# One ring of seven PSUM banks in a causal attention stage, and value products between the scores

## What was changed

The banks of scores, far blocks, relative products, turned weights, near transposes, spread maxima and outputs turned back become one tile of seven banks, taken in the order in which TensorE uses them. Each bank has a semaphore for "full" and one for "read"; a table gives each use its bank and its count. The value products keep their own bank. In TensorE's step the near transposes move from behind the scores to the front, and the value products from behind them to the middle row of scores and far blocks. On VectorE and ScalarE the copy of the near transposes moves to the front of the step as well; ScalarE's spread copy comes behind the first far exponential, and VectorE's ahead of the combination.

```diff
+    BANKS = 7
+    def ring_uses(n, valid):
+        m, j, jw = n - LAGS["turn"], pair_at(n, "relate", valid), pair_at(n, "turn_w", valid)
+        spread, back = group_at(n, "spread", valid), group_at(n, "turn_o", valid)
+        chunks, fars = chunks_at(n, valid), fars_at(n, valid)
+        uses = [("relate", j)] * (j is not None) + [("turn_w", jw)] * (jw is not None) + [("turn", m)] * valid(m)
+        for c in range(max(1, chunks, len(fars))):
+            uses += [("score", n, c)] * (c < chunks)
+            uses += [("far",) + fars[c][:2]] if c < len(fars) else []
+            if c == 0:
+                uses += [("spread", spread)] * (spread is not None) + [("turn_o", back)] * (back is not None)
+        return uses
+    def ring_table(steps, valid, start):
+        uses = [use for n in steps for use in ring_uses(n, valid)]
+        return {use: ((start + x) % BANKS, (start + x) // BANKS + 1) for x, use in enumerate(uses)}
...
-        ps_rw = s.ps("ps_rw", [P, 2, MAX_REL])
-        ps_s = s.ps("ps_s", [P, S_BANKS, GROUP])
-        ps_f = s.ps("ps_f", [P, F_BANKS, GROUP])
-        ps_p = s.ps("ps_p", [P, GROUP])
+        ps = s.ps("ps", [P, BANKS, GROUP])
         ps_o = s.ps("ps_o", [P, GROUP])
...
+            def bank_free(bank, count):
+                if not isinstance(count, int) or count > 1:
+                    pe.wait_ge(bank_read[bank], count - 1)
...
             def spread_max(t, g):
-                pe.wait_ge(turned_out, units(t, 4 * g + 2 + LAGS["spread"] - LAGS["turn"]))
+                bank, count = ring(t, "spread", g)
+                bank_free(bank, count)
...
-            def turn_near(t, m, n, valid):
+            def turn_near(t, m):
                 blocks = min(m % UNITS_HEAD + 1, 3)
                 pe.wait_ge(expd[m % SLOTS], use(t, m))
-                spread, turned_back = group_at(n, "spread", valid), group_at(n, "turn_o", valid)
-                if spread is not None:
-                    pe.wait_ge(spread_out, groups(t, spread))
-                elif turned_back is not None:
-                    pe.wait_ge(o_summed, groups(t, turned_back))
-                elif valid(m - 1):
-                    pe.wait_ge(turned_out, units(t, m - 1))
+                bank, count = ring(t, "turn", m)
+                bank_free(bank, count)
...
             # TensorE's step
+                if valid(m):
+                    turn_near(t, m)
+                rows = max(1, chunks, len(fars))
+                for c in range(rows):
+                    if c < chunks:
                         score_chunk(t, n, c)
                     if c < len(fars):
                         far_block(t, *fars[c])
-                    if c == (steps_here - 1) * SHARED_AT // 4:
+                    if c == 0:
...
-                for what in weighs:
-                    weigh(t, *what, valid)
-                if valid(m):
-                    turn_near(t, m, n, valid)
-                for what in first_weighs:
-                    weigh(t, *what, valid)
+                    if c == (rows - 1) // 2:
+                        for what in weighs:
+                            weigh(t, *what, valid)
...
             # VectorE's step
+                if valid(m) and n % UNITS_HEAD in VECTOR_TURNED:
+                    copy_turned(dve, nc.vector.tensor_copy, t, m, valid)
                 for c in range(max(4, chunks)):
...
-                if valid(m) and n % UNITS_HEAD in VECTOR_TURNED:
-                    copy_turned(dve, nc.vector.tensor_copy, t, m, valid)
...
             # ScalarE's step
                 m = n - LAGS["turn"]
                 if valid(m) and n % UNITS_HEAD not in VECTOR_TURNED:
                     copy_turned(act, copy, t, m, valid)
+                fars = fars_at(n, valid)
+                for c in range(max(1, len(fars))):
...
```

More of the change, by code:

```diff
@@ L1285, in group_at, with fars_at, chunks_at, ring @@
         return m // 4 if m % 4 == 3 and valid(m) else None
+    def fars_at(n, valid):
+        for part in range(4):
+            g = group_at(n, "far", valid, part)
+            if g is not None:
+                return [(g, b, q0) for b, q0 in quarter(far_blocks(g % GPH), part)]
+        return []
+    def chunks_at(n, valid):
+        return len(far_chunks(n % UNITS_HEAD)) + 1 if n >= 0 and valid(n) else 0
+    BANKS = 7
[13 more added lines that the diff above has]
+        return {use: ((start + x) % BANKS, (start + x) // BANKS + 1) for x, use in enumerate(uses)}
+    ring_first = ring_table(range(-LEAD, UNITS), lambda m: m >= 0, 0)
+    ring_body = ring_table(range(UNITS), lambda m: True, len(ring_first))
+    BANK_USES = len(ring_body) // BANKS
+    assert len(ring_body) == BANK_USES * BANKS
+    ring_last = ring_table(range(UNITS + TAIL), lambda m: m < UNITS, len(ring_first) + (turns - 2) * len(ring_body))
+    PERIOD = {"relate": PAIRS, "turn_w": PAIRS, "turn": UNITS, "score": UNITS, "far": GROUPS, "spread": GROUPS, "turn_o": GROUPS}
+    def ring(t, what, at, *piece):
+        key, earlier = (what, at, *piece), (what, at + PERIOD[what], *piece)
+        if isinstance(t, int) and t == 0:
+            return ring_first[key]
+        if isinstance(t, int) and key in ring_last:
+            return ring_last[key]
+        bank, use = ring_body[key if key in ring_body else earlier]
+        return bank, t * BANK_USES + (use - BANK_USES * (1 if key in ring_body else 2))
     with Stage(nc, name) as s:
@@ L1350, in copy_turned @@
             blocks = min(i + 1, 3)
+            bank, count = ring(t, "turn", m)
             group_read(engine, t, g, valid)
-            engine.wait_ge(turned, units(t, m))
+            engine.wait_ge(bank_full[bank], count)
             b0 = PT_AT[g % GPH] + i + 1 - blocks
-            copy(pt[:, b0:b0 + blocks, (i % 4) * P:(i % 4 + 1) * P], ps_p[:, 0:blocks * P].rearrange("p (b q) -> p b q", q=P))\
-                .then_inc(turned_out, 1)
+            copy(pt[:, b0:b0 + blocks, (i % 4) * P:(i % 4 + 1) * P], ps[:, bank, 0:blocks * P].rearrange("p (b q) -> p b q", q=P))\
+                .then_inc(bank_read[bank], 1)
         def copy_w(engine, copy, t, j, valid):
@@ L1360, in copy_w @@
             group_read(engine, t, g, valid)
-            engine.wait_ge(w_turned[j % PAIR_SLOTS], pair_use(t, j))
+            bank, count = ring(t, "turn_w", j)
+            engine.wait_ge(bank_full[bank], count)
             copy(wt[:, g % GPH, :, (j % 2) * 2 * P:(j % 2 + 1) * 2 * P].rearrange("p k (u q) -> p u k q", u=2),
-                 ps_rw[:, :, :].rearrange("p u (k q) -> p u k q", k=2)).then_inc(w_out, 1)
+                 ps[:, bank, :].rearrange("p (u k q) -> p u k q", u=2, k=2)).then_inc(bank_read[bank], 1)
         def copy_spread(engine, copy, t, g):
-            engine.wait_ge(spread_done, groups(t, g))
+            bank, count = ring(t, "spread", g)
+            engine.wait_ge(bank_full[bank], count)
             gi = g % GPH
-            copy(qs[MAX_ROW:ROWS, head_of(g), gi * GROUP:(gi + 1) * GROUP], ps_p[MAX_ROW:ROWS, :]).then_inc(spread_out, 1)
+            copy(qs[MAX_ROW:ROWS, head_of(g), gi * GROUP:(gi + 1) * GROUP], ps[MAX_ROW:ROWS, bank, :])\
+                .then_inc(bank_read[bank], 1)
         def copy_o(engine, copy, t, g):
@@ L1430, in store_r @@
                     reused = not (first and j < PAIR_SLOTS)
-                    wait_both((r_out[sl], cnt[c + 1]), *[(bias_loaded[sl], cnt16[c])] * reused)
+                    bank, count = ring(t, "relate", j)
+                    wait_both((bank_read[bank], count), *[(bias_loaded[sl], cnt16[c])] * reused)
                     sp.dma_start(bias_rows[sl, :, :, P:P + MAX_REL], r_sb[:, sl, :, :]).then_inc(r_stored[sl], 16)
@@ L1496, in turn @@
                                 for b in (4 * (GPH - 1) - 1, 4 * (GPH - 1)):
-                                    bank, place = far_at[k * GPH + GPH - 1, b]
-                                    over.append((far_done[bank], (t - 1 if prev else t) * F_USES[bank] + (place + 1)))
+                                    bank, count = ring(t, "far", k * GPH + GPH - 1 - (GROUPS if prev else 0), b)
+                                    over.append((bank_full[bank], count))
                                 wait_both(*over)
@@ L1552, in score_chunk @@
                 far = far_chunks(i)
-                bank, count = score_bank(t, m, c)
+                bank, count = ring(t, "score", m, c)
                 if c < len(far):
-                    dve.wait_ge(scored[bank], count)
-                    nc.vector.tensor_reduce(top[:, m % 2, c:c + 1], ps_s[:, bank, 0:far[c][1]], AX.X, ALU.max)\
-                        .then_inc(score_out[bank], 1)
+                    dve.wait_ge(bank_full[bank], count)
+                    nc.vector.tensor_reduce(top[:, m % 2, c:c + 1], ps[:, bank, 0:far[c][1]], AX.X, ALU.max)\
+                        .then_inc(bank_read[bank], 1)
                     return
@@ L1561, in score_chunk @@
                 if valid(before):
-                    dve.wait_ge(turned, units(t, before))
```

(109 more changed lines are left out.)

77 lines of the change are left out of this document (23 added, 54 removed).

## The computation

```python
scores = jnp.einsum('bhqd,bhkd->bhqk', Q, K) / SCALE
idx = _rel_idx(s)                       # clip(k - q, -256, 256) + 256
scores = scores + jnp.einsum('bhqd,qkd->bhqk', Q, pek[idx]) / SCALE
scores = jnp.where(causal[None, None], scores, -jnp.inf)
attn = jax.nn.softmax(scores, axis=-1)
out = jnp.einsum('bhqk,bhkd->bhqd', attn, V)
out = out + jnp.einsum('bhqk,qkd->bhqd', attn, pev[idx])
```

## Baseline

| | us |
|---|---|
| time, median of 3 runs | 3189.51 (3189.05 to 3190.66) |
| profiled execution, its own time | 3190.95 |
| its span | 3189.2 |
| TensorE busy (matmul) | 2598.3 (81%) |
| VectorE busy | 1785.8 (56%) |
| ScalarE busy | 1562.6 (49%) |
| DMA moved | 498.84 MB, 156 GB/s |

### Its profile

The page is one execution under the profiler, slowest core; times in us unless marked ns, Lnnn a source line. Parts: engine busy times, 40 slices in busy tenths (PEclk is TensorE's granted clock), DMA queues, the critical chain, the costliest instruction groups (busy, mean ns, idle before and its releaser), DMA issues. The chain is left out here.

```text
span 3189.2 us, 57166 instructions
## 1 busy us (share of the span) xinstructions
PE 2598.3 (81%) x17253; PEld 1414.3 (44%) x17316; DVE 1785.8 (56%) x5645; ACT 1562.6 (49%) x3228; POOL 105.8 (3%) x110
## 2 busy tenths in 40 slices
PE   7477676999793887888888888888888878869998
PEld 4244354666552433333333333333333333337776
DVE  6366565222173776676676667667667666722222
ACT  3255454333242665565566556565556556533332
POOL 3200000000031000000000000000000000000000
PEclk9788787999896999999999899999999999989999
DMA  6887875311164776776676676676767667651110
GB/s 186 167 102 115 104 115 98 94 40 46 44 193 147 220 217 200 214 208 206 198 219 201 183 220 202 200 212 203 211 192 225 193 197 226 195 143 34 40 26 20
DMA packets 471980, 498.84 MB, mean 156 GB/s; under 512 B 114996, under 2 KB 431848, under 8 KB 471784
## 3 DMA queue, kind: packets, MB, share of 16 engines
q1 hardware_dynamic: 471784, 496.63, 58.4%
HBM read 276.27 MB, written 220.21 MB: 156 GB/s over the span
## 5 line engine op out<-in xcount | busy, mean ns | idle before, releaser
L1556 DVE TENSOR_REDUCE ca_top<-ca_ps_s 128x1 f32<-128x512 f32 (+3 forms) x896 | 503.9, 585 | 211.6 <-PE ca_ps_s L1736 207.9
L1736 PE MATMUL ca_ps_s<-ca_ks,ca_qs 96*128 96x512 bf16 (+3 forms) x1408 | 428.4, 345 | 93.3 <-DVE ca_top L1556 77.6
L1667 ACT ACTIVATE ca_pt<-ca_ps_f 128x512 f32<-128x512 f32 (+3 forms) x896 | 432.1, 521 | 114.9 <-PE ca_ps_f L1772 111.0
L1808 PE MATMUL ca_ps_o<-ca_pt,ca_vh 128*17 128x512 f32 (+3 forms) x2560 | 374.0, 564 | 0.0
L1751 PE MATMUL ca_ps_p<-ca_ident,ca_p 128*128 128x128 f32 x1440 | 279.5, 302 | 113.5 <-ACT ca_qs L1641 82.2
L1751 PEld LDWEIGHTS ca_ps_p<-ca_ident,ca_p 128*128 128x128 f32 x1440 | 160.7, 146 | 426.1 <-issue 297.3
L1772 PE MATMUL ca_ps_f<-ca_qs,ca_ks 99*128 99x512 bf16 (+3 forms) x896 | 300.6, 356 | 51.2 <-ACT ca_pt L1667 47.8
L1681 ACT ACTIVATE ca_p<-ca_p,ca_negtop 128x384 f32<-128x384 f32 (+2 forms) x512 | 301.4, 589 | 18.7 <-DVE ca_negtop L1576 18.7
L1641 ACT ACTIVATE ca_pt<-ca_ps_p 128x384 f32<-128x384 f32 x256 | 125.6, 490 | 358.5 <-PE ca_ps_p L1751 358.1
L1571 DVE CUSTOM_DVE_ANT_0 ca_p<-ca_ps_s,ca_bias 128x384 f32<-128x384 f32 (+2 forms) x512 | 271.0, 529 | 44.7 <-issue 44.2
L1641 ACT ACTIVATE ca_r_sb<-ca_ps_rw 128x512 f32<-128x512 f32 x256 | 151.6, 592 | 212.1 <-PE ca_ps_rw L1709 209.4
(11 more groups left out here) (208 smaller groups left out, 3804.6 us busy)
## 6 DMA issues: line engine op xcount, KB each, us to landing
ca_bias<-bias_rows SPq DMA_DIRECT2D x256, 384.0 KB, 4.3
prob_rows<-ca_p SPq DMA_DIRECT2D x256, 384.0 KB, 4.4
bias_rows<-ca_r_sb SPq DMA_DIRECT2D x256, 256.0 KB, 4.0
ca_w<-prob_rows SPq DMA_DIRECT2D x256, 256.0 KB, 4.0
wa_ks<-qk_a SPq DMA_DIRECT2D x48, 288.0 KB, 19.1
qk_a<-pa_parts SPq DMA_DIRECT2D x32, 384.0 KB, 2.6
wa_qs<-qk_a SPq DMA_DIRECT2D x48, 256.0 KB, 17.1
qk_b<-pb_parts SPq DMA_DIRECT2D x32, 384.0 KB, 2.7
```

The lines of the kernel that those rows point to most:

```text
L1556: nc.vector.tensor_reduce(top[:, m % 2, c:c + 1], ps_s[:, bank, 0:far[c][1]], AX.X, ALU.max)\
L1667: nc.scalar.activation(pt[:, PT_AT[g % GPH] + b, q0:GROUP], ps_f[:, bank, q0:GROUP], ACT.Exp)\
L1736: nc.tensor.matmul(ps_s[:, bank, 0:keys], qs[0:STACK, k, i * P:(i + 1) * P], ks[0:STACK, k, k0:k0 + keys], start=True, stop=True).then_inc ...
L1808: done = nc.tensor.matmul(ps_o[ct * CT:ct * CT + DV, q0:GROUP], left, right[:, q0:GROUP], start=n < tiles, stop=n >= len(parts) - tiles, s ...
```

## Measured

Change in run time: -4.7%.

The changed kernel takes 3037.09 us (median of 4 runs, 3033.54 to 3041.6) against 3189.28 us beside it: a ratio of 0.9525, 95% interval 0.951 to 0.954, or 152 us less. All of it lies in the causal stage: its last instruction now ends at 2,674.8 us of the span, before at 2,824.2 us (not at about 2,805, as was read ahead of the prediction), and 365.0 us follow in both.

What follows compares the result with a forecast made beforehand. Hand-overs bound the causal stage: (141.5 + 57) us of TensorE waits, scaled by 1780/1600 to 221 us, less about 45 us, left 175 us saved. Forecast 3015 us, 2915 to 3125 in 8 of 10 cases.

Steps and rivals of the forecast that it cites:

- The diagnosis: Causal stage, about 1,780 us: no engine is full (VectorE busy 136 of 200 us), so hand-overs between engines bound it.
- the 75% that was forecast: VectorE's busy share in the causal stage after the change, forecast at about 75%.
- the 175 us of the sum: Causal stage: 221 us of removed TensorE waits, less about 45 us given back, leaves 175 us.
- Transposes against spread maxima, 141.5 us "should go": TensorE's waits for copies out of the bank both share, 75.5, 24.5 and 41.5 us over 1,600 us, should go.
- Score and far banks, half of 114 us: TensorE waits 70.5 and 43.2 us for score and far banks over 1,600 us; half was taken off.
- The reason given beside it: With seven banks and value products between scores, VectorE has two chunks to reduce while TensorE multiplies.
- 45 us given back: Causal stage: one late reader holds up every product; far exponentials and bias and weight DMA round trips close in.
- The stated danger: TensorE stops each step for the slower of ScalarE and VectorE; 0.15 us more per unit gives 3265 us; slower 0.11.

## Afterwards

### Why the prediction was right, and where its sum was not

**The main cause.** The kernel became 152 us faster (3189 to 3037 us) mainly because TensorE no longer waits for a PSUM bank that a copy has not emptied. With the ring of seven banks alone, and every engine in its old order, the kernel took 3057.5 us, 133 us less: TensorE's idle time before the near transposes fell from 103.0 us in 1,600 us to 0.7 us in 1,400 us, and before scores and far blocks from 113.7 to 24.8 us in the same stretches. The new order adds the rest: with the near transposes moved to the front as well, and the value products left behind the scores, it took 3021.4 us. The value products in mid-step then cost about 15 us. The new order on the old banks took 3111.7 us, 79 us less. There the idle time before scores and far blocks fell to 15.0 us in 1,400 us, while the products that still share a bank went on waiting for its copies. So ring and order both remove the waits before scores and far blocks, and only the ring those of the shared bank.

**The diagnosis was right.** The prediction said that hand-overs bound the stage and that no engine is full. After the change VectorE is busy 145 us of 200 instead of 136, near the 75% that was forecast, and 152 us is close to the 175 us of the sum. Three terms were wrong in size, though, two one way and one the other, so that the sum came within 23 us is in part luck.

**Transposes against spread maxima, 141.5 us "should go".** 100.0 us of it did: the near transposes stood 75.5 and 24.5 us in 1,600 us for a copy of the spread, and 0.3 us in 1,400 us now. The other 41.5 us ended with a copy out of the shared bank too, but the bank was not what made it late. The lists of waits, 1,200 to 2,600 us (total, times, longest), for the kernel before, the changed kernel, and the ring with the old order:

```profile
DVE ca_p L1567 <- issue: 56.0, 13, 5.3
PE ca_ps_p L1761 <- DVE ca_pt L1354: 41.5, 13, 4.2
...
DVE ca_pt L1370 <- issue: 62.0, 13, 5.4
PE ca_ps L1789 <- DVE ca_pt L1370: 45.1, 13, 4.1
...
DVE ca_p L1590 <- issue: 87.3, 14, 7.5
```

They were 13 waits of up to 4.2 us, all for VectorE's copy, and VectorE itself sat idle 13 times, 56.0 us, before that, with nothing in the trace that ended it ("issue"). After the change VectorE has 13 such pauses, 62.0 us, before the copy that now comes first, and TensorE stands 45.1 us behind them, before the far blocks. With the ring and the old order VectorE paused 87.3 us, and TensorE stood 84.1 us before the spread maxima. The number of waits and their length should have been read, not only the sum and the name of the releaser: the spread comes about 98 times in that stretch (392 products, four at a time), and 13 waits of 3 us are not its doing. The pauses lie 113 us apart before and 104 us after, as long as two heads take, which is one turn of the loop; no run isolated its cause. The trace has a hint: in each of the pauses, in every run, queue 14, which carries instructions, moves one or two packets, where in the mean one comes in 16 to 19 us. Which engine's instructions they are is not shown.

**Score and far banks, half of 114 us.** The waits on a reader of the bank went almost entirely: 110 us in 1,600 us before, about 5 us in 1,400 us after, but for the 45.1 us behind VectorE's pause. This term was too small by half. The reason given beside it, value products that keep VectorE fed, was not needed: with them behind the scores these waits stayed small (18.7 us before the scores in 1,400 us), and the kernel was about 15 us faster.

**45 us given back.** The prediction named DMA round trips that close in, but sized them too low and missed which. Once a head, 384 KB of the next q are loaded by the queue that also carries the bias and weight round trips. TensorE's wait for q in 1,400 us of the kernel before:

```profile
L1709 PE MATMUL ca_ps_rw<-ca_pek_s,ca_qs 96*128 96x256 bf16 x396 | 79.9, 284 | 7.1 <-DMA ca_qs<-qk_b 6.8
```

These 6.8 us are now 101.6 us. Three runs show that this is not about one wait. With q's loads kept but waited for by no product, the time stayed (3039.3 us), and TensorE waited 117.5 us for weights instead. With the loads issued ahead of a bias load, the time stayed as well (3039.8 us). With the loads left out it fell to 2879.0 us, by 152 (ratios) to 158 us (medians), which is 5.1 to 5.3 us for each of 30 heads. The burst delays what stands behind it: the store of weights issued right behind q's loads landed after 8.5 us in the median of 27 heads, where 4.5 us is the median of all such stores. The Trainium skill, "DMA: Bandwidth & Descriptors", section "Queues, rings and completion order", says that each DMA engine takes a ring's descriptors in order, and that an issuing engine has one ring on each; the 8.5 against 4.5 us fit that, though they can't tell order from shared bandwidth.

One late round trip is not the whole of it. Loads of k, as large as q's, follow in the next steps, and the store of weights behind the first two of them landed after 8.3 us in the median. With q's loads left out that one still took 9.0 us, the store ahead of it 3.7 us, and TensorE waited 0.7 us for weights in 1,280 us. So the changed stage bore one late store of weights a head; with q's loads there are two in a row.

TensorE's granted clock fell with the stalls: in the four microseconds behind one of 5.51 us it was 0.50, the lower level of 1.2 GHz, and without the loads it was 0.96 to 0.97 in stretches of 200 us, where the changed kernel had 0.90 to 0.94. How much of the time is the clock's was not separated.

**The stated danger** (ring order couples ScalarE and VectorE, 3265 us) showed only at VectorE's pause: the 45.1 us before the far blocks are TensorE coming round the ring to banks that the pausing VectorE has yet to read. All the other waits of its matmuls for a reader are 0.4 us at most each, of its weight loads 0.9 us.

**Open.** Which part of the ring's 133 us comes from taking the shared bank apart, and which from letting every product use any bank, was not run. Whether the burst cost as much in the kernel before, where other waits may have hidden it, was not run either; the store behind q's loads landed as late there (8.1 us in the median), so the delay is not new, only TensorE's wait behind it. Nor was it separated whether the transfer itself or the 2.3 us that SyncE takes to issue it weighs more, nor why value products in mid-step cost about 15 us.

### What to carry to other kernels

Look for a bank that products with different readers share, and for banks split in fixed numbers: here one ring over seven banks took 133 us off by itself. When a wait is removed, price what stands next; and before working on the new one, take its cause away (leave the transfer out) and not only the wait, because without the wait the time here did not move at all. Divide a wait's total by its count: a few long ones, once a loop turn or once a head, can have another cause than many short ones under the same name.

### What the runs showed of the hardware that was not expected

A burst of 384 KB of loads, 11.8 of 499 MB over all heads, held up dependent round trips on the same queue enough to cost 5.1 to 5.3 us a head, and issuing it ahead of a bias load made no difference (3039.8 against 3037.1 us). VectorE pauses once in what the count and the spacing make a turn of the loop, before the first thing that it does in the turn: 4.3 us in the mean before (56.0 us in 13 pauses), 4.8 us after (62.0 in 13), 6.7 us with the ring alone (86.8 in 13).
